# Waits of a delta-rule doubling step: each PSUM reader waits for its own matmul group

## What was changed

In `chain_step` the number that TensorE's semaphore has reached is kept after each of the three matmul groups (`pa`, `pb`, `pc`), and each reader of a PSUM tile waits for the number of its own group in place of the last one. In the preparation of a chunk, the number of ScalarE's semaphore that a group's steps wait for is set anew after the copies of both groups.

```diff
                 b.emit("dv", "tensor_tensor", ws["NT"][0], rp3(PSC.ap[:, 0:1024]), bc(maskUn),
                        ALU.mult, inc=sDV)
+                ws["c_ac"] = sAC.n
...
         def chain_step(ws, j):
             cur, nxt = j % 2, 1 - j % 2
+            pa = pb = None
             if j < 6:
                 if j < 5:
                     b.use(PSA)
...
                                start=True, stop=True, inc=(sPE if h == HG - 1 else None))
+                    pa = sPE.n
                 b.use(PSB)
...
                            start=True, stop=True, inc=(sPE if h == HG - 1 else None))
+                pb = sPE.n
             b.use(PSC)
...
                        start=True, stop=True, inc=(sPE if h == HG - 1 else None))
+            pc = sPE.n
             if j < 6:
                 if j < 5:
-                    b.wait("ac", sPE)
+                    b.wait("ac", sPE, pa)
                     b.emit("ac", "copy", ws["Nb"][nxt], rp3(PSA.ap), inc=sAC)
                     b.free(PSA, sAC)
-                b.wait("dv", sPE)
+                b.wait("dv", sPE, pb)
                 b.emit("dv", "tensor_copy", ws["NT"][nxt], rp3(PSB.ap), inc=sDV)
                 b.free(PSB, sDV)
-            b.wait("dv", sPE)
+            b.wait("dv", sPE, pc)
             b.emit("dv", "tensor_tensor", ws["R"], ws["R"],
                    PSC.ap.rearrange("p (a b) -> p a b", a=HG), ALU.add, inc=sDV)
```

## The computation

```python
xn = _layernorm(x)                                   # x: [4, 2048, 2048]
q, k, v = heads(xn @ Wq), heads(xn @ Wk), heads(silu(xn @ Wv))   # 16 heads of 128
q, k = l2n(q) * 128**-0.5, l2n(k)
beta = sigmoid(xn @ Wb)
def step(S, inp):                                    # over the 2048 tokens
    qt, kt, vt, bt = inp
    delta = (vt - einsum('bhk,bhkv->bhv', kt, S)) * bt[..., None]
    S = S + kt[..., None] * delta[:, :, None, :]
    return S, einsum('bhk,bhkv->bhv', qt, S)
s = rmsnorm(o) @ Wo
g = silu(moe(xn))            # 16 experts, top 4 weighted, and a shared one
x = x + s * g
```

## The kernel as it stood

| what | value |
|---|---|
| time, median of 2 runs | 7867.82 us (7665.16 and 8070.47) |
| the profiled execution's own time | 7538.55 us |
| span in the profile, slowest core | 7537.0 us (cores 7474.5 to 7537.0) |
| busy: TensorE / VectorE / ScalarE | 5960.4 / 2082.9 / 1024.5 us |
| chain that ended last, by engine | PE 68%, DVE 12%, DMA 7%, issue 7%, ACT 6% |
| mean granted TensorE clock | 0.856 of full speed |

### One profiled run, no edit

How to read it: one execution, slowest core, us unless ns; L and a number is a source line. 1 busy time by engine, 2 the same in 40 slices (tenths; PEclk the granted TensorE clock), 3 DMA queues, 4 the chain that set the end, 5 groups by cost and what they waited for, 6 DMA issues and landing times.

```text
span 7537.0 us, 88297 instructions; the slowest of 8 cores (7474.5 to 7537.0 us)
## 1 busy us (share of the span) xinstructions
PE 5960.4 (79%) x36344; PEld 3569.5 (47%) x36344; DVE 2082.9 (28%) x2851; ACT 1024.5 (14%) x1168; POOL 1007.7 (13%) x1137
## 2 busy tenths in 40 slices
PE   2845555794355553699999999999999999999995
PEld 1323443341144442255666556665566655665454
DVE  3015555201355543121222122221222212222123
ACT  4131222113421223000000000000000000000000
POOL 0200000120000000012111121121211212112120
PEclk9965555797555555899999999999999999999997
DMA  3710000372000001268677676676767767676775
GB/s 97 67 17 1 1 1 1 37 75 23 0 1 1 1 1 23 34 70 81 68 74 78 66 81 69 74 77 71 77 71 76 77 71 77 71 75 73 71 77 126
DMA packets 1206944, 401.32 MB, mean 53 GB/s; under 512 B 995568, under 2 KB 1198320, under 8 KB 1202464
## 3 DMA queue, kind: packets, MB, share of 16 engines
q0 software_dynamic: 1201952, 362.13, 47.0%
q1 hardware_dynamic: 4608, 33.56, 1.3%
HBM read 749.11 MB, written 8.39 MB: 101 GB/s over the span
## 4 chain that ended last, share of the span: by engine, by line
PE 68%; DVE 12%; DMA 7%; issue 7%; ACT 6%; POOL 1%; DVEq 0%; ACTq 0%; SPq 0%; POOLq 0%
PE PSC L61 34%; PE PSA L61 17%; PE PSB L61 16%; DVE r L61 11%; ACT r L61 5%; DMA r<-w_up 2%; DMA r<-w_down 2%; POOL r L61 1%; DMA r<-x_own 1%; DMA r<-wk 1%; DMA r<-wv 1%; DMA r<-sw_up 1%; DVE mean_c L61 1%; DMA r<-wo 0%; DMA fc<-fconst 0%
## 5 line engine op out<-in xcount | busy, mean ns | idle before, releaser
L61 PE MATMUL PSC<-r 128*128 128x256 bf16 (+2 forms) x16160 | 2820.7, 338 | 343.7 <-DVE r L61 310.4
L61 PEld LDWEIGHTS PSC<-r 128*128 128x128 bf16 x16160 | 1633.5, 104 | 1451.4 <-issue 431.5
L61 PE MATMUL PSA<-r 128*128 128x512 bf16 (+2 forms) x9088 | 1515.4, 327 | 364.1 <-DVE r L61 241.1
L61 PE MATMUL PSB<-r 128*128 128x512 bf16 (+2 forms) x9312 | 1510.7, 322 | 159.4 <-DVE r L61 128.5
L61 PEld LDWEIGHTS PSA<-r 128*128 128x128 bf16 x9088 | 876.0, 104 | 989.5 <-issue 466.4
L61 PEld LDWEIGHTS PSB<-r 128*128 128x128 bf16 x9312 | 899.2, 106 | 714.4 <-issue 202.3
L61 DVE TENSOR_TENSOR r<-r,PSC 128x256 f32<-128x256 f32 (+1 forms) x768 | 739.4, 963 | 525.4 <-PE PSC L61 525.4
L61 POOL DMA_DIRECT2D r<-w_gate x352 | 309.2, 887 | 1874.6 <-DVE r L61 1874.6
L61 DVE TENSOR_TENSOR r<-r 128x512 bf16<-128x512 bf16 (+4 forms) x540 | 306.7, 575 | 653.4 <-ACT r L61 513.2
L61 DVE TENSOR_TENSOR r<-PSC,r 128x512 bf16<-128x512 f32 x176 | 121.7, 692 | 1035.9 <-ACT r L61 1035.9
L61 ACT CAST r<-PSA 128x1024 bf16<-128x1024 f32 (+1 forms) x202 | 200.7, 995 | 1486.6 <-PE PSC L61 860.6
(11 more groups left out here) (63 smaller groups left out, 1503.7 us busy)
## 6 DMA issues: line engine op xcount, KB each, us to landing
r<-w_gate POOLq DMA_DIRECT2D x352, 256.0 KB, 5.1
r<-w_up POOLq DMA_DIRECT2D x352, 256.0 KB, 7.6
r<-w_down POOLq DMA_DIRECT2D x128, 704.0 KB, 8.4
r<-wk POOLq DMA_DIRECT2D x64, 256.0 KB, 5.2
r<-x_own SPq DMA_DIRECT2D x16, 1024.0 KB, 5.6
r<-wv POOLq DMA_DIRECT2D x64, 256.0 KB, 5.2
r<-sw_gate POOLq DMA_DIRECT2D x44, 256.0 KB, 5.0
r<-sw_up POOLq DMA_DIRECT2D x44, 256.0 KB, 7.8
```

The source lines that it names most:

```text
L61: ins = getattr(E, meth)(*args, **kw)
```

## On the chip

New time over old: 0.9544, so faster.

| | before | after |
|---|---|---|
| median of all executions | 7626.48 us (10 runs, from 7507.76) | 7359.54 us (11 runs, from 7170.81) |
| ratio, undisturbed executions | | 0.9544, 95% interval 0.95 to 0.9588 |
| the profiled execution's own time | 7538.55 us | 7192.47 us |
| span in the profile, slowest core | 7537.0 us | 7190.5 us |
| mean granted TensorE clock, slowest core | 0.856 | 0.902 |

The change makes the kernel 4.6% faster.

The account below looks back on a forecast made before the run. No engine was taken as full: a loop of waits around the single PSC tile bounds the passes. 7538.55 - 209 = 7330 us, with some 10 us from the clock 7320 us; range 7160 to 7600.

Parts of the forecast that it names:

- a step would fall from 5.71 us to the 4.62 us of the last step: Recurrence passes: with PSB's copy under the PSC matmuls, every step takes 4.62 us; 13.1 us a chunk.
- all 16 chunks gain alike: Prefix and own passes: 13.1 us a chunk, 209 us over 16, if the prefix pass has the same steps.
- it all reaches the end: After the two passes: nothing later starts before they end, so all 209 us reach the kernel's end.
- the clock would add some 10 us: TensorE in the passes: a denser stream may raise the clock; some 10 us, between nothing and 211 us.
- 209 us from the copy: Both recurrence passes: PSB's copy leaves the wait between PSC and add; 13.1 us a chunk over 16 chunks.
- the next squares fit under the add: TensorE in a step: ScalarE's earlier copy lets the squares, 2.1 us or so, run between PSC groups.
- The way to no change: Experts' 4457 us stage: clock 2% off 0.98 costs 89 us, leaving 7420 us; within 2% had chance 0.14.

## Afterwards

### Why the prediction was right in its mechanism and too small in its size

**Main cause.** VectorE's copy of PSB waited for the PSC matmuls, which it doesn't read, and so stood with the add between one PSC group and the next. With its own wait it moved under the next PSC matmuls, and the shorter loop then let TensorE's clock rise. The whole change took the kernel to 0.9544 of its time. With VectorE's wait alone changed, a chunk of the own pass took 96.8 us, with the whole change 95.2, and before 116.2; with ScalarE's wait alone (and the line in the preparation) 114.8, and that kernel's time was 1.0016 of before. With a copy of the same shape put back between PSC and the add, and all else as changed, a chunk took 113.0 us.

**That a step would fall from 5.71 us to the 4.62 us of the last step, which has no copy: right, at the clock of before.** After, the first step of a chunk still ran at that clock: it has a copy, its PSC matmuls took 1.88 us, and it took 4.62 us (1951.07 to 1955.69).

**That all 16 chunks gain alike, and that it all reaches the end: right.** A chunk lost 21.3 us in the prefix pass and 21.0 us in the own pass, 338 us in all, and the spans differ by 346.5 us.

**That the clock would add some 10 us: the step that failed.** The forecast was 209 us from the copy and 10 from the clock, 7320 us, a ratio of 7320 / 7538.55 = 0.971; measured was 0.9544. The 209 us are the price of the copy at 1.2 GHz; the other 338 - 209 = 129 us, by difference, came with the clock. The granted clock in the passes rose from 0.56 and 0.57 to 0.73. Of the 224 PSC groups of the two passes 154 took under 1.1 us, where before 2 did, and a step with such a group was 3.78 us and not 4.62. The prediction had this term's bounds, nothing to 211 us, and put the case near the lower one with no row for it. A row for it was at hand in the timeline of before:

```profile
2151.08 1.61 PE L61 MATMUL PSC<-r 128*128 128x256 bf16 x8 [0.38 <-DVE r L61]
...
2154.60 0.61 PE L61 MATMUL PSB<-r 128*128 128x128 bf16 x8
```

There, single PSC groups took 1.61 us in place of 1.88 and PSB groups 0.61 us in place of 1.06: the clock already rose and fell within a chunk, and less waiting then held it up.

**What makes the clock rise.** It isn't that TensorE's groups follow one another at once. With ScalarE's copy late, TensorE paused about 1.46 us in front of the PSA groups, and 129 of the 224 PSC groups still took under 1.1 us; with the extra copy in the loop, PSC, PSA and PSB followed one another with no pause, and only 50 did. For the most part the clock went with how much a step waits in total: a loop shortened by VectorE's copy, or a second set of PSB matmuls into the pauses of the old loop (a chunk of the own pass 110.9 us in place of 116.2, with more work), raised it. No run tells less waiting from more matmuls in the same time, and the total isn't all of it: in a step of 5.75 us TensorE waited 2.17 us in one piece with the extra copy and 1.46 + 0.56 = 2.02 us in two pieces before, and yet the granted clock of the own pass was 0.63 with the extra copy and 0.57 before. The Trainium skill ("TensorE: Matmul & The Clock Gate", section "What's actually happening") says that "the default state is throttled, and activity releases the throttle"; the runs agree: with the old waits, the second set of PSB matmuls took the own pass from 0.57 to 0.69.

**That the next squares fit under the add: right, but ScalarE's earlier copy was hardly needed for it.** With that copy late, PSA and PSB at 2.4 GHz (0.61 us each) still ended under the add of 2.29 us, and the step was 3.79 to 3.82 us against 3.78.

**The way to no change, a lower clock in the experts' stage: it didn't come.** That stage was at 0.98 before and after.

**What stays open.** The 209 and 129 us are a split by the price of a step at 1.2 GHz; the two effects aren't independent, since the clock rose with the shorter loop and fell when a copy was put back into it. Which property of the loop the clock answers to isn't shown. Why the first step or two and the last two of a chunk stay at 1.2 GHz after the change wasn't tried.

### What to carry to other kernels

A wait for all that an engine has been given so far ties a reader to work that it doesn't read; look in the chain of waits for an instruction that comes between two others which alone depend on one another, and give it the count of its own producer. Price the removed wait from a step of the same loop that lacks the instruction, as the last step did here (4.62 us), and then ask what the engine clock does in the shorter loop: if groups of one shape come in two durations before the change, as PSB's 0.61 and 1.06 us did here, the clock rises and falls already, and the step's price at either clock belongs in the sum. Of several waits that are loosened together, only the one on the loop pays: the other two parts of this change together were worth about 1 us of the 21 us that a chunk lost.

### What was not expected of the hardware

- A kernel with more matmuls ran faster: with the eight PSB matmuls of each step issued twice, its passes took 94 us less, and the clock went from 0.57 to 0.69 in the own pass.
- The clock stayed up in most steps with a pause of 1.46 us in front of PSA in each step of 3.8 us (ScalarE's copy late: 129 of 224 PSC groups took under 1.1 us). Where one pause of about 2.2 us stood behind three groups that followed one another at once (an extra copy in the loop), it mostly didn't (50 of 224).
